# First maxima phase: scores of four heads and half of the keys at a time, in four row groups and four banks

**Profiler page.** The page is one execution under the profiler, slowest core; times in us unless marked ns, Lnnn a source line. Parts: engine busy times, 40 slices in busy tenths (PEclk is TensorE's granted clock), DMA queues, the critical chain, the costliest instruction groups (busy, mean ns, idle before and its releaser), DMA issues.

```text
span 476.4 us, 7523 instructions; the slowest of 8 cores (467.9 to 476.4 us)
## 1 busy us (share of the span) xinstructions
PE 396.6 (83%) x3189; PEld 239.7 (50%) x3189; DVE 155.9 (33%) x297; ACT 153.8 (32%) x248; POOL 7.6 (2%) x30
## 2 busy tenths in 40 slices
PE   2999999978796995892899999887978877779985
PEld 2986567866464454761465445432433333323551
DVE  2447587746664972134211121101001001010110
ACT  3384466854754782243112112101010110100100
POOL 2000000010001000002000000000000000000000
PEclk9999999988999565695599999957567597575676
DMA  7995451556499609506399999999999999999990
GB/s 187 296 338 205 150 215 79 190 138 258 159 316 330 255 4 309 220 3 252 109 321 323 343 338 341 345 345 336 323 333 344 345 349 335 343 334 331 348 354 22
DMA packets 19452, 124.67 MB, mean 262 GB/s; under 512 B 3084, under 2 KB 3220, under 8 KB 4700
## 3 DMA queue, kind: packets, MB, share of 16 engines
q1 hardware_dynamic: 19420, 124.20, 76.8%
HBM read 123.99 MB, written 0.20 MB: 261 GB/s over the span
## 4 chain that ended last, share of the span: by engine, by line
DMA 28%; PE 22%; DVE 1%; SPq 1%; ACT 1%; issue 1%
DMA ring<-in_moe_gate 21%; PE moe_gu L1161 8%; PE moe_fb L1184 7%; DMA ring<-in_moe_down 7%; PE moe_rb L1161 2%; PE moe_yb L1161 2%; SPq L1397 1%; PE moe_ob L1199 1%; PE moe_gu L1145 1%; PE moe_fb L1153 0%; PE moe_yb L1133 0%; DVE work L1286 0%; PE moe_rb L1128 0%; ACT KT L1238 0%; DVE best L1285 0%
## 5 line engine op out<-in xcount | busy, mean ns | idle before, releaser
L1161 PE MATMUL moe_gu<-ring,xe 128*32 128x512 f32 x512 | 85.6, 750 | 16.9 <-DMA ring<-in_moe_gate 15.3
L1184 PEld LDWEIGHTS moe_fb<-both,KT 128*128 128x128 f32 x512 | 74.5, 231 | 35.6 <-issue 34.3
L1308 DVE COPY KT<-moe_gu 128x512 f32<-128x512 f32 x32 | 22.1, 692 | 199.9 <-PE moe_gu L1161 199.9
L1184 PE MATMUL moe_fb<-both,KT 128*128 128x24 f32 x512 | 77.8, 304 | 0.2 <-ACT KT L1244 0.2
L1244 ACT COPY KT<-moe_gu 128x512 f32<-128x512 f32 x32 | 18.7, 585 | 114.0 <-PE moe_gu L1161 114.0
L499 PE MATMUL trunk_big<-w,ctxT 128*128 128x512 f32 (+1 forms) x144 | 41.8, 440 | 0.0
L1161 PEld LDWEIGHTS moe_gu<-ring,xe 128*32 128x32 f32 x512 | 13.1, 120 | 49.5 <-issue 42.9
L499 PEld LDWEIGHTS trunk_big<-w,ctxT 128*128 128x128 f32 (+1 forms) x144 | 27.8, 200 | 12.1 <-issue 5.2
L1161 PE MATMUL moe_rb<-ring,hT 128*32 128x512 f32 x128 | 23.8, 841 | 8.0 <-DMA ring<-in_moe_down 7.1
L254 ACT ACTIVATE work<-trunk_big 128x1200 f32<-128x1200 f32 x16 | 18.7, 1170 | 29.2 <-PE trunk_big L246 29.2
L1250 ACT ACTIVATE sg<-moe_fb 128x96 f32<-128x96 f32 x32 | 8.0, 250 | 61.0 <-PE moe_fb L1184 61.0
(11 more groups left out here) (192 smaller groups left out, 405.4 us busy)
## 6 DMA issues: line engine op xcount, KB each, us to landing
ring<-in_moe_gate SPq DMA_DIRECT2D x32, 1024.0 KB, 31.9
ring<-in_moe_up SPq DMA_DIRECT2D x32, 1024.0 KB, 32.9
ring<-in_moe_down SPq DMA_DIRECT2D x32, 1024.0 KB, 32.5
ring<-in_ffn SPq DMA_DIRECT2D x12, 1024.0 KB, 8.8
ring<-in_kv SPq DMA_DIRECT2D x3, 1024.0 KB, 15.2
ring<-in_wq SPq DMA_DIRECT2D x2, 1024.0 KB, 10.9
ring<-in_wo SPq DMA_DIRECT2D x2, 1024.0 KB, 12.9
ring<-in_ctx SPq DMA_DIRECT2D x4, 361.0 KB, 8.5
```

Source lines behind the costliest of these rows:

```text
L1161: last = nc.tensor.matmul(bank[t * ST:(t + 1) * ST, :], operand(t), w[:, t * BANK:(t + 1) * BANK], start=start, stop=stop)
L1184: last = nc.tensor.matmul(fb[:, p % 2, at:at + CAP], parts[:, 2 * (p % 2) + k, t * P:(t + 1) * P], both[:], start=True, stop=True)
L1308: nc.vector.tensor_copy(parts[:, 2 * (p % 2) + 1, :], gu[:, (2 * p + 1) % 3, :]).then_inc(up_out, 1)
```

**Timings so far.**

| what | measured |
|---|---|
| median of 3 runs | 482.45 us (480.29 to 483.17) |
| profiled execution, span of its slowest core | 478.46 us, 476.4 us |
| busy in the span: TensorE matmul, VectorE, ScalarE | 83%, 33%, 32% |
| window 33.8 to 68.9 us: TensorE, VectorE, ScalarE busy | 34.28, 24.19, 19.72 of 35.10 us |
| the same window: granted clock, DMA share | 0.95, 0.52 |
| window 170 to 240 us: DMA share | 0.46 |
| window 240 to 476 us: DMA share | 0.95 |
| taking one values unit out (L705, ScalarE) | 0.59 us |
| one half of the weights' remainder (L831, VectorE) | 1.22 us |

**Task.**

```python
# layer 0, cross attention (16 heads of 32, 100 queries, 722 keys per core)
q, k, v = query @ wq_w.T + wq_b, value @ wk_w.T + wk_b, value @ wv_w.T + wv_b
scores = einsum('bhqd,bhkd->bhqk', q, k) / sqrt(32)
attn = softmax(scores)                       # exp(s - max(s)) / sum
out = einsum('bhqk,bhkd->bhqd', attn, v) ... @ dense_w.T + dense_b
# layer 0, feed-forward: weights rounded to -1, 0, 1
scale = 1.0 / clip(mean(abs(w)), 1e-05)
wq = clip(round(w * scale), -1.0, 1.0) / scale
# layer 1: a second attention over the same context, then 8 experts of 512 x 2048
```

**Modification.** TensorE now computes, in eight steps, four heads of scores against one half of the keys (361 columns), one head in each of the four row groups of the array and in each of four banks. VectorE takes one reduction over the four banks, which gives four partial maxima; the two halves are joined by a minimum of the negated maxima after the last step. There is one set of four banks, so step s waits for maximum s-1. The sum over partitions of the magnitudes gets a bank of its own and stands behind the fill of step 3; VectorE's side work is spread over the eight steps, with the first rounding behind the maximum of step 4. The order of work on ScalarE is not changed.

```diff
-        first_sets = [big[:, 2 * k:2 * k + 2, :] for k in range(3)]
+        first_set, first_sum_bank = big[:, 0:HPC, :], big[:, 4, :]
...
-        SUM_HEAD, SUM_UNITS, SUM_AT = 4, {K1 + 3: 1, K1 + 7: 2}, 400
+        SUM_STEP, SUM_UNITS, SUM_AT = 3, {K1 + 3: 1, K1 + 7: 2}, 400
...
-                def first_score(h):
-                    if h == 0:
+                def first_scores(step):
+
+                    c, half = divmod(step, 2)
+                    if step == 0:
                         pe.wait_ge(k_act, len(FIRST_KEYS_ACT))
                         pe.wait_ge(k_dve, len(FIRST_KEYS_DVE))
                         pe.wait_ge(Q.q_out, 1)
-                    if h == 2:
+                    else:
+                        pe.wait_ge(max0_ready, step)
+                    if step == 2:
                         pe.wait_ge(Q.q_out, 2)
-                    if h >= 3:
-                        pe.wait_ge(max0_ready, h - 2)
-                    c, r = h // HPC, DH * (h % HPC)
-                    bank = first_sets[h % 3]
-                    for half in range(2):
-                        last = nc.tensor.matmul(bank[0:NQ, half, 0:KHALF], S.QM[r:r + DH, c, 0, :], KT0[r:r + DH, c, half * KHALF:(half + 1) * KHALF], start=True, stop=True)
-                    if h == SUM_HEAD:
-                        last = sum_partitions(0, bank[:, 0, :])
+                    for g in range(HPC):
+                        rows = slice(g * DH, (g + 1) * DH)
+                        last = nc.tensor.matmul(first_set[0:NQ, g, 0:KHALF], S.QM[rows, c, 0, :], KT0[rows, c, half * KHALF:(half + 1) * KHALF], start=True, stop=True)
                     last.then_inc(score0_mm, 1)
...
-                for p in range(NH // 2):
-                    first_score(2 * p)
-                    first_score(2 * p + 1)
+                for step in range(2 * DC):
+                    first_scores(step)
                     fill(at, min(end, at + FILL))
                     at = min(end, at + FILL)
-                pe.wait_ge(max0_ready, NH + 1)
+                    if step == SUM_STEP:
+                        sum_partitions(0, first_sum_bank).then_inc(first_sum_mm, 1)
+                pe.wait_ge(max0_ready, 2 * DC + 1)
...
-                for h in range(NH):
-                    if h == SUM_HEAD:
+                for step in range(2 * DC):
+                    c, half = divmod(step, 2)
+                    dve.wait_ge(score0_mm, step + 1)
+                    nc.vector.tensor_reduce(S.tops[0:NQ, c, :, half:half + 1], first_set[0:NQ, :, 0:KHALF], axis=AX, op=ALU.max, negate=True).then_inc(max0_ready, 1)
+                    if step == 1:
+                        magnitude(0, 3)
+                    if step == SUM_STEP - 1:
                         sum_pieces(0)
-                    dve.wait_ge(score0_mm, h + 1)
-                    bank = first_sets[h % 3]
-                    if h == SUM_HEAD:
-                        link(nc.vector.tensor_scalar(S.w_step[:, 0:1], bank[:, 0, SUM_AT:SUM_AT + 1], MEAN, 1e-5, ALU.mult, ALU.max))
+                    if step == SUM_STEP:
+                        w_rest_half(2, 0)
+                    if step == SUM_STEP + 1:
+                        dve.wait_ge(first_sum_mm, 1)
+                        link(nc.vector.tensor_scalar(S.w_step[:, 0:1], first_sum_bank[:, SUM_AT:SUM_AT + 1], MEAN, 1e-5, ALU.mult, ALU.max))
                         weight_scale(0)
-                    nc.vector.tensor_reduce(S.tops[0:NQ, h // HPC, h % HPC, 0:1].unsqueeze(2), bank[0:NQ, :, 0:KHALF], axis=AXY, op=ALU.max, negate=True).then_inc(max0_ready, 1)
-                    if h == 3:
-                        magnitude(0, 3)
-                    if h in (5, 7, 9, 11):
-                        round_piece(0, (h - 5) // 2)
-                    if h == 8:
-                        w_rest_half(2, 0)
-                    if h == 10:
+                        round_piece(0, 0)
+                        round_piece(0, 1)
+                    if step == SUM_STEP + 2:
                         w_rest_half(2, 1)
-                dve.wait_ge(max0_ready, NH)
+                        round_piece(0, 2)
+                    if step == SUM_STEP + 3:
+                        round_piece(0, 3)
+                dve.wait_ge(max0_ready, 2 * DC)
+                link(nc.vector.tensor_tensor(S.tops[0:NQ, :, :, 0], S.tops[0:NQ, :, :, 0], S.tops[0:NQ, :, :, 1], ALU.min))
                 nc.vector.tensor_copy(S.tops[0:NQ, :, :, 1], S.tops[0:NQ, :, :, 0]).then_inc(max0_ready, 1)
```

More of the change, by code:

```diff
@@ L310, in trunk_stage @@
         Q = Queries(nc, S, m)
-        score0_mm, max0_ready = sem("score0_mm"), sem("max0_ready")
-        first_sets = [big[:, 2 * k:2 * k + 2, :] for k in range(3)]
+        score0_mm, max0_ready, first_sum_mm = sem("score0_mm"), sem("max0_ready"), sem("first_sum_mm")
+        first_set, first_sum_bank = big[:, 0:HPC, :], big[:, 4, :]
         tops0, y0 = big[:, 5, :], big[:, 5, :]
```

**Effect.** The kernel now needs 1.2% more time.

The changed kernel takes 485.67 us in the median of 4 runs (485.37 to 489.96), the kernel before 481.92 us in 4 runs (480.29 to 483.17). The ratio is 1.0118, with a 95% interval of 1.006 to 1.0176: slower, by 2.9 to 8.5 us. The profiled execution took 485.53 us; its slowest core is core 0, with a span of 483.5 us.

The account below looks back on a forecast made before the run. TensorE's order of work was taken to set the stage's length: 38.7 us where 34.8 us stood, 3.9 us longer, plus 1.6 us for a lower clock. Forecast 488 us, 8 in 10 between 483.5 and 492.

Parts of the forecast that it names:

- The two waits: TensorE stalls in the fills of steps 4 and 6, for values unit 5 and key unit 1: 5.2 and 4.6 us.
- The scores: Scores on different row groups partly overlap, seven slots becoming five: 1.0 us a step, 3.2 us gained over eight.
- the rival in which the scores overlap almost fully: Scores at 0.6 us and the clock holds: takes 4.8 us back, ends at 483 us; no chance of its own given.
- wait of about 1.2 us for the partition sum: TensorE's wait inside head 4 of the kernel before, about 1.2 us, which the change was to remove.
- The clock after a wait: After a stall the clock probably falls, as in the slow fill of the kernel before: 1.6 us added.
- The length before: Stage from first scores at 33.8 us to transposes of the maxima at 68.6 us: 34.8 us in the kernel before.
- a delay here reaches the end whole: Transposes start everything after; expert weights stream at full DMA rate from about 226 us, so the whole delay should arrive.

**Why the direction was right, and which terms were mis-sized.**

**The main cause.** The change puts the sum of the magnitudes and the roundings of the first feed-forward matrix later among TensorE's fills, while ScalarE's fixed order keeps its copies of values units (groups of twelve matmuls, whose results share two banks) behind the conversions of those roundings. TensorE therefore stood for 4.8 and 4.2 us, waiting for banks. With the new scores kept and the side work put back to its old place the kernel took 477.07 us instead of 485.67; with the old scores and only the side work moved it took 491.59 instead of 482.20 (the kernel before, 13 runs beside it); with the change kept and only ScalarE's copies put ahead of its conversions it took 477.86.

The phase from the first scores to the transposes, in the median of the eight cores, separates the two parts of the change:

| phase, us | side work early | side work late | late costs |
|---|---|---|---|
| old scores | 33.4 | 44.6 | 11.2 |
| new scores | 28.9 | 40.0 | 11.1 |
| new scores give | 4.5 | 4.6 | |

The late place costs about the same with either form of the scores, and the new scores give about the same with either place, so 11.1 us lost and 4.5 us gained make up the 6.6 us by which the phase grew. That the two costs agree to 0.1 us is partly chance, for their makeup differs: the waits are 4.8 and 4.2 us with the new scores, and 3.6 to 3.7 us each on most cores with the old ones.

**The two waits, forecast as 5.2 and 4.6 us.** Measured 4.82 and 4.24 us, and 4.8 and 4.2 us on every core. This held, and so did the chain behind them: maximum, rounding, conversion, copy. TensorE did not go round the blocked unit: between 51.7 and 56.5 us of the changed kernel it had 0.04 us of work, though the maximum that the next step's scores wait for ended at 52.35 us; these scores started at 59.77 us. The Trainium skill states in "TensorE: Matmul & The Clock Gate", section "Step-by-step: what each phase is for", that matmuls stay in program order and only weight loads are pulled ahead. This trace agrees: the order of TensorE's matmuls held through both waits.

**The scores, forecast as 1.0 us a step instead of 1.4.** The forecast let some neighbours on different row groups overlap, so that seven slots of time become five; this estimate failed in size. In the changed kernel's trace the fill starts 0.80 us after the scores (39.01 to 39.81 us), where it took 1.39 us for the two heads before (37.94 to 39.33 us): 4.7 us less over eight steps, not 3.2. The 0.80 us lie midway between the forecast and the 0.6 us of the rival in which the scores overlap almost fully. A row of the kernel before shows what was missed. There the partition sum cuts one pair of heads in two, and the second head stands alone from 43.98 us until the fill at 45.37 us:

```profile
43.98 1.46 PE L550 MATMUL trunk_big<-KT,QM 32*100 32x361 f32 x4
```

One head alone took 1.39 us at a granted clock of 1.00, as long as two heads on two row groups. So the two heads of a pair overlapped fully already, and four instructions on one row group went with 1.39 us, two with 0.80 us. At a lone head's price two heads would take 2.78 us, by estimate; two row groups made that 2.0 times faster and four row groups 3.5 times. The Trainium skill, in "TensorE: Matmul & The Clock Gate", section "Part 3: Packing small matmuls — row/col tiling", says that matmuls of 32 rows in distinct row groups run at the same time, and gives 3.07 times for four of them. The trace agrees that they overlap; the figure here is 3.5 times by the estimate above, and 1.39/0.80 = 1.7 times over the order before.

The same row corrects the forecast's wait of about 1.2 us for the partition sum. From the pair's start at 42.08 us to its fill at 45.37 us 3.29 us passed instead of 1.39 us; of the 1.9 us more, 1.39 us are the second head without its partner, 0.31 us the sum, and about 0.2 us a wait. The run with new scores and early side work gained 4.5 us in the whole phase: the step with the sum gained 0.9 us more than the others, and breaks near the end, around waits of 0.4 and 0.2 us, took about as much back.

**The clock after a wait, forecast as 1.6 us.** The step failed in size. The table compares the changed kernel (late, core 0) with the kernel that has the new scores and the side work in its old place (early, core 4), from one step's start to the next:

| stretch | late, us | early, us | difference | of it waits |
|---|---|---|---|---|
| start to step 4 | 14.30 | 15.16 | -0.86 | -0.69 |
| step 4 to 5 | 10.01 | 3.53 | 6.48 | 4.82 |
| step 5 to 6 | 3.48 | 3.11 | 0.37 | 0 |
| step 6 to 7 | 8.08 | 3.81 | 4.27 | 3.63 |
| step 7 to transposes | 3.93 | 3.25 | 0.68 | -0.62 |

The waits of the fourth row are 4.24 us less the 0.44 and 0.17 us that the early kernel had there; in the last row the wait for the last maximum was 0.24 us against 0.86. In the four rows from step 4 on, the work itself took 1.66 + 0.37 + 0.64 + 1.30 = 4.0 us longer. Almost all of it is lower clock: the granted clock was 0.50 and 0.55 behind the waits, and 1.00 in every stretch of the early kernel. The shorter wait at the end covered 0.6 us, so the phase paid 3.4 us. The forecast had one slow stretch; there were two.

**The length before, taken as 34.8 us, with a low-clock fill in it.** This step failed: it was read from the one core on the profile's page. Five of the eight cores took 33.3 to 33.4 us and did that fill of eleven matmuls in 2.8 us; only three, with 4.2 to 5.1 us for it, took 34.9 to 36.5 us.

So the phase grew by 6.6 us, where 5.5 us were forecast: the length before was 1.4 us shorter and the clock took 1.8 us more, while the scores gave 1.5 us more and the waits took 0.7 us less. That errors of this size left only 1.1 us is partly luck.

**That a delay here reaches the end whole.** The phase changed by +6.6 us in the change, by -4.5 us with the side work put back, by +11.2 us with only the side work moved, and by -4.9 us with ScalarE's copies put ahead. Against the kernel before, the median time changed by +3.8, -5.1, +9.4 and -4.3 us, and by the ratios of runs by +5.7 (2.9 to 8.5), -5.4 (-8.6 to -2.3), +9.8 (7.1 to 12.5) and -4.0 us (-5.9 to -2.0). Signs and order agree, and each interval holds the phase's change; whether all of it arrives is not settled, since the intervals are 4 to 6 us wide. The stream of the expert weights, on which the forecast built this, ran at a DMA share of 0.99 only from about 236 us on in the kernel before, not from 226 us (0.18 and 0.26 in the windows from 226 to 230 and from 230 to 236 us). The forecast time of 488 us was 2.3 us above the median, inside its range.

**What to carry to other kernels.**

When side work is moved along one engine's order, follow it through every engine that consumes it: list what stands behind it there, and check which banks those instructions free and when the matmuls need them. An instruction that frees a bank for the busy engine should not stand behind one that waits for slack work; here a reordering of one engine alone turned a loss of about 1% into a gain of about 1%. And a wait of some microseconds in a busy matmul stage is to be priced with the slow work behind it, which here added 3.4 us to the phase, on 8.5 us of waits.

**What was not expected of the hardware.**

One maximum over four banks (1444 elements a row) took 1.66 us and two over 722 took 1.73 us together, so the wider reduction saves little of VectorE's time; the gain of the new form lies on TensorE.

The later clock differs from core to core within one execution, and the spans differ by more than this change is worth. In the changed kernel the windows from 150 to 190 us of core 0 and core 3 (us, then busy time of the matmuls, weight loads, VectorE, ScalarE and GpSimd, granted clock, DMA share, GB/s) were:

```profile
150.00:190.00 40.00, 34.88 (x128) 21.48 (x128) 26.59 (x56) 23.39 (x52) 1.27 (x1) 0.57 0.44 159
```

```profile
150.00:190.00 40.00, 31.69 (x202) 20.07 (x206) 29.07 (x63) 25.28 (x52) 0.00 (x0) 0.71 0.61 224
```

Their phases of first maxima ended within 0.1 us of each other, at 75.3 and 75.2 us, and their spans were 483.5 and 472.5 us. So two cores that were level after the phase ended 11.0 us apart; how much of that the clock made is not shown. The phase, measured on eight cores, is therefore the steadier measure of the parts of this change than the total time.
